# A new order of the calls on four engines in a Mamba-2 block with a quantised feed-forward

### What does this kernel compute?

```python
h = x * rsqrt(mean(x * x) + EPS) * norm_w
proj = einsum('bsd,od->bso', h, in_proj_w)            # gate | hid, B, C | dt
hBC = silu(causal_conv(proj[hBC], conv_w, conv_b))    # 4 taps
dt = softplus(dt + dt_bias)
A_cs = cumsum(-exp(A_log) * dt)                       # in each chunk
M = einsum('bcihn,bcjhn->bcijh', C, B) * exp(segsum)
Y_diag = einsum('bcijh,bcjhp->bcihp', M, hid * dt)
Y_off = einsum('bclhn,bchpn,bhcl->bclhp', C, prev_states, exp(A_cs))
y = (Y_diag + Y_off + Dp * hid) * silu(gate)
y = y * rsqrt(mean over the group of y * y + EPS) * gnorm_w
x = layernorm(x + x + einsum('bsd,od->bso', y, out_proj_w))
x = layernorm(x + (silu(x @ gate_w) * (x @ up_w)) @ down_w)
```

### What does the change do?

The functions, their waits, their operations and their buffers stay. What changes is the list of calls at the end of the programs of TensorE, ScalarE, VectorE and GpSimd; the DMA queue's list stays. The list of TensorE from `y_from_state(g7, 1)` on, with the whole feed-forward, is unchanged. The diff, cut to the head, a piece of the body and the end:

```diff
 # TensorE
             item(0, 1)
+            steps(0)
             item(0, 2)
-            steps(0)
...
             hid_tokens(0, 2)
+            scores(0)
             item(1, 2)
+            hid_tokens(0, 4)
             item(1, 3)
-            hid_tokens(0, 4)
             hid_tokens(0, 5)
             item(1, 4)
+            hid_tokens(0, 6)
+            decay_logs(0, 0)
             item(1, 5)
-            scores(0)
-            hid_tokens(0, 6)
             hid_tokens(0, 3)
+            decay_logs(0, 1)
             hid_tokens(0, 7)
-            item(1, 6)
-            decay_logs(0, 0)
-            decay_logs(0, 1)
             decay_logs(0, 2)
             decay_logs(0, 3)
+            item(1, 6)
...
 # ScalarE
             split_unit(0)
-            split_unit(1)
             h_hi(0)
             h_hi(1)
             h_hi(2)
             h_hi(3)
+            split_unit(1)
+            w_dt_hi()
+            decay_rates()
             split_unit(2)
-            w_dt_hi()
...
+            hi("o", g7, 3)
+            y_hi(g7, 0)
+            square(g7)
+            y_hi(g7, 1)
             ffn_hi(5)
             ffn_hi(6)
-            hi("o", g7, 3)
-            y_hi(g7, 0)
-            y_hi(g7, 1)
             ffn_hi(7)
-            square(g7)
...
 # VectorE
             mean_square_x(1)
+            x_normed(0)
+            own_doubled()
+            x_normed(1)
             mean_square_x(2)
-            x_normed(0)
             mean_square_x(3)
-            x_normed(1)
             x_normed(2)
-            own_doubled()
             x_normed(3)
...
             y_lo(g7, 0)
-            y_lo(g7, 1)
             scaled(8)
             mean_square(g7)
+            y_lo(g7, 1)
+            ffn_lo(6)
             scaled(9)
...
 # GpSimd
             x_rstd(1)
+            triangle()
             x_rstd(2)
             x_rstd(3)
-            rows_picked()
             split_unit(0)
+            w_dt_lo()
+            triangles_bf16()
+            identity_bf16()
             split_unit(1)
+            pick_heads(0)
             split_unit(2)
-            w_dt_lo()
-            pick_heads(0)
             split_unit(3)
```

More of the change, by code:

```diff
@@ L866, in _ @@
             item(1, 9)
+            item(1, 10)
+            y_diag(0, 0)
             y_from_state(0, 0)
             hid_tokens(1, 0)
-            item(1, 10)
             hid_tokens(1, 1)
@@ L872, in _ @@
             item(1, 11)
-            y_diag(0, 0)
             item(2, 0)
             y_diag(0, 1)
+            item(2, 1)
             y_channels(0, 0)
-            item(2, 1)
             decay_logs(1, 0)
+            item(2, 2)
+            scores(1)
             hid_tokens(1, 2)
-            item(2, 2)
-            hid_tokens(1, 4)
-            scores(1)
             item(2, 3)
             decay_logs(1, 1)
+            hid_tokens(1, 4)
+            decay_logs(1, 2)
+            hid_tokens(1, 5)
             item(2, 4)
@@ L887, in _ @@
             project_out(0, 1)
-            hid_tokens(1, 5)
             y_channels(0, 1)
-            decay_logs(1, 2)
+            item(2, 5)
             decay_logs(1, 3)
             states(1, 0)
-            item(2, 5)
             item(2, 6)
             item(2, 7)
+            y_from_state(1, 0)
+            hid_tokens(1, 3)
+            project_out(0, 2)
             hid_tokens(1, 6)
[L897 to L900, removed]
             item(2, 8)
             item(2, 9)
+            project_out(0, 3)
+            hid_tokens(1, 7)
+            hid_tokens(2, 0)
             item(2, 10)
-            hid_tokens(2, 0)
-            y_from_state(1, 0)
+            y_diag(1, 0)
             states(1, 1)
-            y_diag(1, 0)
             hid_tokens(2, 1)
@@ L957, in _ @@
             item(4, 2)
+            decay_logs(3, 2)
             item(4, 3)
-            decay_logs(3, 2)
+            states(3, 0)
             y_channels(2, 1)
-            states(3, 0)
             item(4, 4)
+            item(4, 5)
             decay_logs(3, 3)
-            item(4, 5)
+            project_out(2, 0)
             hid_tokens(3, 5)
-            project_out(2, 0)
             project_out(2, 1)
             item(4, 6)
+            hid_tokens(3, 6)
             item(4, 7)
+            project_out(2, 2)
+            project_out(2, 3)
             y_from_state(3, 0)
             hid_tokens(3, 3)
-            project_out(2, 2)
-            project_out(2, 3)
             item(4, 8)
-            hid_tokens(3, 6)
             item(4, 9)
             item(4, 10)
+            hid_tokens(3, 7)
+            hid_tokens(4, 0)
             y_diag(3, 0)
-            hid_tokens(4, 0)
             item(4, 11)
-            hid_tokens(3, 7)
             item(g5, 0)
             hid_tokens(4, 1)
+            states(3, 1)
             hid_tokens(4, 2)
-            states(3, 1)
             item(g5, 1)
+            scores(4)
+            y_diag(3, 1)
+            y_from_state(3, 1)
             y_channels(3, 0)
-            scores(4)
-            y_from_state(3, 1)
-            y_diag(3, 1)
             item(g5, 2)
+            hid_tokens(4, 4)
             decay_logs(4, 0)
-            hid_tokens(4, 4)
             item(g5, 3)
+            decay_logs(4, 1)
             y_channels(3, 1)
-            decay_logs(4, 1)
             decay_logs(4, 2)
+            decay_logs(4, 3)
             item(g5, 4)
@@ L1032, in _ @@
             item(g6, 4)
+            hid_tokens(g5, 5)
             decay_logs(g5, 1)
+            project_out(4, 0)
+            y_channels(4, 1)
             decay_logs(g5, 2)
+            item(g6, 5)
             decay_logs(g5, 3)
-            y_channels(4, 1)
-            project_out(4, 0)
             project_out(4, 1)
-            hid_tokens(g5, 5)
-            item(g6, 5)
             item(g6, 6)
             item(g6, 7)
+            project_out(4, 2)
+            hid_tokens(g5, 3)
             hid_tokens(g5, 6)
-            hid_tokens(g5, 3)
-            project_out(4, 2)
+            states(g5, 0)
             project_out(4, 3)
-            states(g5, 0)
+            item(g6, 8)
             hid_tokens(g5, 7)
-            item(g6, 8)
+            hid_tokens(g6, 0)
             item(g6, 9)
-            hid_tokens(g6, 0)
             item(g6, 10)
-            hid_tokens(g6, 1)
             states(g5, 1)
             y_diag(g5, 0)
+            hid_tokens(g6, 1)
+            y_from_state(g5, 0)
             item(g6, 11)
-            y_from_state(g5, 0)
+            item(g7, 0)
             y_diag(g5, 1)
             y_from_state(g5, 1)
-            item(g7, 0)
+            scores(g6)
             item(g7, 1)
+            y_channels(g5, 0)
             hid_tokens(g6, 2)
-            scores(g6)
-            y_channels(g5, 0)
             item(g7, 2)
@@ L1069, in _ @@
             decay_logs(g6, 1)
+            hid_tokens(g6, 5)
+            item(g7, 4)
             decay_logs(g6, 2)
-            item(g7, 4)
+            states(g6, 0)
             project_out(g5, 0)
+            item(g7, 5)
+            y_channels(g5, 1)
+            hid_tokens(g6, 6)
             decay_logs(g6, 3)
-            y_channels(g5, 1)
-            states(g6, 0)
-            hid_tokens(g6, 5)
             project_out(g5, 1)
-            item(g7, 5)
-            hid_tokens(g6, 6)
             item(g7, 6)
@@ L1425, in _ @@
             silu(0, "h3")
-            hi("p", 0, 7)
+            silu_gate(0, 0)
             hi("p", 1, 0)
-            silu_gate(0, 0)
+            silu(0, "B")
             tap(0, "h6")
+            silu(0, "C")
             hi("p", 1, 1)
-            hi("p", 1, 3)
[L1432 to L1436, removed]
+            split_bc(0)
+            silu(0, "h4")
+            tap(0, "h7")
+            silu(0, "h5")
@@ L1437, in _ @@
+            weights()
+            hi("p", 1, 3)
             silu_gate(0, 1)
+            silu(0, "h6")
+            x2_hi(0, 0)
+            tap(1, "h0")
+            silu(0, "h7")
             hi("p", 1, 2)
-            tap(1, "h0")
-            x2_hi(0, 0)
+            tap(1, "h1")
             x2_hi(0, 1)
[L1442 to L1445, removed]
             silu(1, "h0")
+            hi("p", 1, 4)
+            hi("p", 1, 6)
@@ L1474, in _ @@
+            silu(1, "B")
             m_hi(0, 1)
-            state_hi(0, 0)
-            state_hi(0, 1)
+            silu(1, "C")
+            silu_gate(1, 0)
             hi("p", 2, 0)
             hi("p", 2, 1)
+            tap(1, "h6")
+            m_hi(0, 2)
             hi("o", 0, 1)
[L1480 to L1485, removed]
+            tap(1, "h7")
+            x2_hi(1, 0)
             m_hi(0, 3)
-            tap(1, "h7")
@@ L1505, in _ @@
             decays(1, 0)
+            x2_hi(1, 2)
             tap(2, "h3")
+            hi("p", 2, 4)
+            hi("p", 2, 6)
+            tap(2, "B")
             decays(1, 1)
-            hi("p", 2, 6)
+            square(0)
+            hi("o", 0, 2)
+            y_hi(0, 1)
+            tap(2, "C")
             m_hi(1, 0)
-            x2_hi(1, 2)
```

(277 more changed lines are left out.)

773 lines of the change are left out of this document (349 added, 424 removed).

### What did one profiled run look like?

The page is one execution under the profiler, slowest core; times in us unless marked ns, Lnnn a source line. Parts: engine busy times, 40 slices in busy tenths (PEclk is TensorE's granted clock), DMA queues, the critical chain, the costliest instruction groups (busy, mean ns, idle before and its releaser), DMA issues.

```text
span 461.5 us, 8651 instructions; the slowest of 8 cores (454.3 to 461.5 us)
## 1 busy us (share of the span) xinstructions
PE 433.2 (94%) x2914; PEld 238.6 (52%) x2914; DVE 377.9 (82%) x642; ACT 379.0 (82%) x610; POOL 370.3 (80%) x248
## 2 busy tenths in 40 slices
PE   2899989999999999999999999999999999759995
PEld 2364554564554554555555555555555554428682
DVE  3379997889888988997789778988888899866784
ACT  4589899799998988889989999999889988725351
POOL 6878779986879888698998699978997999954250
PEclk9999999999999999999999999999999999997998
DMA  7825943764484447154575354535553353175210
GB/s 211 292 70 173 258 129 100 253 180 133 142 269 140 136 130 232 53 175 153 180 238 172 113 162 149 189 118 174 173 184 108 130 177 98 45 193 185 91 50 23
DMA packets 24379, 71.33 MB, mean 155 GB/s; under 512 B 6147, under 2 KB 6957, under 8 KB 24336
## 3 DMA queue, kind: packets, MB, share of 16 engines
q1 hardware_dynamic: 24336, 70.78, 48.6%
HBM read 70.09 MB, written 0.67 MB: 153 GB/s over the span
## 4 chain that ended last, share of the span: by engine, by line
PE 72%; DVE 8%; ACT 6%; issue 5%; POOL 5%; DMA 3%; SPq 1%; POOLq 0%; ACTq 0%; DVEq 0%
PE bank L479 20%; PE bank L481 20%; PE bank L480 20%; PE bank L604 4%; DMA wst<-w_in 3%; DVE hid L1930 3%; POOL wr L2784 3%; ACT wr L1168 2%; PE bank L740 2%; PE bank L579 1%; PE bank L658 1%; PE bank L493 1%; PE bank L497 1%; PE bank L500 1%; POOL x L2800 1%
## 5 line engine op out<-in xcount | busy, mean ns | idle before, releaser
L2784 POOL TENSOR_TENSOR wr<-wst,wr 128x1024 bf16<-128x1024 f32 x104 | 223.3, 2166 | 27.7 <-ACT wr L1168 27.6
L1930 DVE SCALAR_TENSOR_TENSOR hid<-bank,cparam,hid 128x511 f32<-128x511 f32 (+2 forms) x192 | 141.2, 745 | 23.3 <-ACT hid L1197 19.8
L1168 ACT ACTIVATE wr<-wst 128x1024 bf16<-128x1024 f32 x104 | 106.1, 1052 | 5.1 <-DMA wst<-w_in 3.8
L479 PE MATMUL bank<-hT,wr 128*128 128x512 bf16 (+1 forms) x304 | 108.9, 363 | 1.3 <-DVE hid L1930 0.6
L480 PE MATMUL bank<-hT,wr 128*128 128x512 bf16 (+1 forms) x304 | 109.0, 362 | 0.0
L481 PE MATMUL bank<-hT,wr 128*128 128x512 bf16 (+1 forms) x304 | 108.9, 362 | 0.0
L2800 POOL TENSOR_TENSOR x<-x2f,x 128x512 bf16<-128x512 f32 x48 | 56.3, 1181 | 11.9 <-ACT x L1270 11.9
L1197 ACT ACTIVATE hid<-bank,cparam 128x512 f32<-128x512 f32 x64 | 49.6, 776 | 18.4 <-PE bank L481 12.9
L479 PEld LDWEIGHTS bank<-hT,wr 128*128 128x128 bf16 x304 | 29.7, 98 | 34.1 <-DVE hid L1930 3.2
L481 PEld LDWEIGHTS bank<-hT,wr 128*128 128x128 bf16 x304 | 29.7, 98 | 32.1
L480 PEld LDWEIGHTS bank<-hT,wr 128*128 128x128 bf16 x304 | 29.7, 98 | 28.9
(11 more groups left out here) (282 smaller groups left out, 948.8 us busy)
## 6 DMA issues: line engine op xcount, KB each, us to landing
wst<-w_in SPq DMA_DIRECT2D x72, 512.0 KB, 4.6
wst<-w_out SPq DMA_DIRECT2D x32, 512.0 KB, 4.5
fst<-wgu SPq DMA_DIRECT2D x8, 512.0 KB, 6.8
wst<-wgu SPq DMA_DIRECT2D x6, 512.0 KB, 4.2
fw<-sgu SPq DMA_DIRECT2D x4, 512.0 KB, 7.9
wst<-wdn SPq DMA_DIRECT2D x4, 512.0 KB, 5.6
fst<-wdn SPq DMA_DIRECT2D x3, 512.0 KB, 6.3
hid<-x SPq DMA_DIRECT2D x4, 256.0 KB, 4.3
```

The costliest lines, as they stand in the source:

```text
L479: pe.matmul(out_ap, a_hi, b_hi, start=first, stop=False)
L1168: act.activation(wr[:, 0, n % RS, :], wst[:, r % RW, :], ACT.Copy).then_inc(S["act_Wh"], 1)
L1930: dve.scalar_tensor_tensor(out=o, in0=src, scalar=cparam[:, g, i, 3 - d:4 - d], in1=o, op0=ALU.mult, op1=ALU.add).then_inc(S[("dve_tap1", ...
L2784: pool.tensor_tensor(wr[:, 1, n % RS, :], wst[:, RAW_AT["unit", n] % RW, :], wr[:, 0, n % RS, :], ALU.subtract).then_inc(S["pool_Wl"], 1)
```

### What were the times without the change?

| | |
|---|---|
| time, median of 3 (lowest to highest) | 462.2 us (461.59 to 462.82) |
| span of the profiled execution (slowest core; the cores take 454.3 to 461.5) | 461.5 us |
| TensorE busy | 433.2 us (94%), 2914 matmuls |
| VectorE, ScalarE, GpSimd busy | 377.9, 379.0, 370.3 us |
| chain that ended last: TensorE, VectorE, ScalarE, GpSimd, issue | 72, 8, 6, 5, 5% of the span |
| TensorE waited for the gated product yt (L2043) | 1.8 us, twice |

### What did the forecast say?

TensorE was taken to bound the kernel, busy for 433 of 461.5 us, so only its 28.3 us of waiting could be won. The sum was 462.2 - 0.9 - 1.5 + 0.5 = 460.3 us, range 457.5 to 463.5 us.

### Faster or slower?

New time over old: 1.0167, so slower.

The changed kernel took 470.33 us (median) beside 462.03 us for the kernel before: a ratio of 1.0167, with a 95% interval from 1.0142 to 1.0193. It is slower by 7.7 us by that ratio, where 460.3 us was predicted. The medians of some kernels hold one execution in which the cores of a die ran slower (517.95 us here, 469.8 us being the median of the other three), and the ratios leave such executions out. The profiled execution spans 466.5 us on its slowest core (core 3); the eight cores take 462.7 to 466.5 us.

What follows compares the result with a forecast made beforehand.

Steps and rivals of the forecast that it cites:

- less some 0.5 us for new waits: Body: some 0.5 us lost, as strictly ordered queues put many VectorE and ScalarE calls ahead of others that TensorE needs.
- counted nothing for the tail: Tail, TensorE's 1.8 us wait for the gated product: no change; the second half is needed only after 12 matmuls, 2.6 us.
- 1.5 us from the body's waits: Body, 60 to 400 us: scores, decay logarithms and out-projections nearer their inputs save a third to half of 4.5 us idle.
- 0.9 us at the head: Head: with ScalarE's split of the second weight unit behind the four activations, they start some 0.9 us earlier; 0.9 us gained.
- The warning that was given: VectorE, groups from 36 us: one waiting call holds up convolutions, each of eight groups loses about 0.3 us; 464 us.
- The chance of 0.23 for a slower kernel: Whole kernel: chance 0.23 of slower by over 0.3%, beside 0.48 for faster by over 0.3% and 0.29 for within 0.3%.

### Why was the prediction wrong?

**The main cause.** The change made the kernel slower by 7.7 us, and most of it, 6.3 us, comes from one helper of five short calls on VectorE, `scale_parts`, which the new order moved out of a gap of GpSimd to a stretch where GpSimd splits weights. There the five calls took 5.4 us in place of 1.5: two of them, of 0.25 and 0.33 us, lasted 2.07 and 2.14 us, as long as one weight split on GpSimd (2.12 us). The convolution that frees TensorE's next bank stood right behind, and TensorE waited 3.25 us for it. The old kernel with this one call moved late took 469.98 us (ratio 1.0166, the whole change 1.0167). The changed kernel with the call in its late place, but written as calls that GpSimd does not stretch (it leaves out the second and third parts of the scales), took 464.26 us (ratio 1.0030). So the meeting with GpSimd, and not the place in the queue, is worth 6.3 us, the difference of the ratios 1.0167 and 1.0030. Moving the call, unaltered, to an earlier gap of GpSimd gave back 3.9 us (465.91 us), as that place brought a wait of its own, 0.76 us, and more cores lost clock at the next wait.

**What the 6.3 us consist of.** On the slowest core of the profiled execution the wait is half of it, and the clock the other half. After the wait, TensorE's matmuls of 512 columns started 0.43 us apart in place of 0.216. Three stretches of the changed kernel's slowest core, with the clock as the third column from the right, show it:

```profile
141.60:144.70 3.10, 0.00 (x0) 0.00 (x0) 2.96 (x7) 2.49 (x3) 2.56 (x3) 0.88 0.68 242
144.80:150.80 6.00, 6.00 (x15) 2.14 (x16) 3.27 (x5) 0.68 (x2) 2.88 (x2) 0.50 0.59 182
150.80:156.00 5.20, 5.20 (x28) 2.64 (x27) 4.27 (x8) 4.61 (x11) 3.56 (x3) 1.00 0.00 0
```

TensorE, busy up to then, fell idle for 3.25 us (the first row lies inside that) and was then granted half of its clock, 1.2 of 2.4 GHz, for the 6.0 us of the second row, all of them busy. Half of those 6.0 us is lost, 3.0 us, and with the wait of 3.25 us that is 6.25 us on this core. Set matmul beside matmul with the kernel whose calls are not stretched, core 1 falls behind by 3.4 us at the wait and by 6.1 to 6.2 us once the clock is back, and that lag stays to 400 us. Other cores lost less to the clock: core 7 fell behind by 3.4 us at the wait and by nothing after it, and lost 1.7 us to the clock at the next wait. A busy share of 100% hides this; the clock and the starts tell it.

**The step that failed: "less some 0.5 us for new waits".** The prediction allowed 0.5 us for calls that now stand ahead of others in VectorE's and ScalarE's queues. It priced a call by its old duration, and a wait by its length alone. One moved call cost a wait of 3.25 us and a fall of the clock. A second, the low half of feed-forward unit 0, took 3.16 us in place of 1.21 beside a split, and TensorE waited 2.58 us soon after. With `scale_parts` in the earlier gap, putting this one back as well took the kernel from 465.91 to 465.06 us, a gain that the intervals do not separate. Putting back the order of VectorE, ScalarE and GpSimd in the last out-projection and the feed-forward too took it to 463.32 us; there one low half had taken 3.03 us in place of 1.22. The prediction had counted nothing for the tail, looking only at whether the last split product would be ready in time. The sign that a duration does not move with its call stood in the trace of the kernel before: of four low halves of the same size on VectorE one took 1.21 us and another 2.14 us (the numbers are the shortest, the middle and the longest in ns).

```profile
L2092 DVE TENSOR_TENSOR fw<-fst,fw x4: 1212/1644/2139, 161.4 to 305.4; 128x1024 bf16<-128x1024 f32 x4
```

**The step that failed second: 1.5 us from the body's waits.** TensorE was idle for 4.5 us in three stretches of the body, and a third of it was credited to the new order. It did not come. With the two calls and the order of the last out-projection and the feed-forward put back, the kernel still took 463.32 us, a ratio of 1.0015, while its head is worth 0.9978 by itself. If the two add up, what is left of the new order costs 0.37%, 1.7 us (1.0015 less 0.9978), even without the worst of the meetings (the two intervals, 1.0001 to 1.0029 and 0.9960 to 0.9996, do not meet). From 60 to 395 us TensorE was idle for 3.0 to 4.3 us in the kernel before and for 5.3 to 5.9 us in this one, on the six cores whose matmul records are complete. This kernel's waits show new ones in place of old:

```profile
PE bank L479 <- DVE sth L1999: 1.2, 1, 1.2
...
PE bank L479 <- POOL wr L2784: 0.9, 2, 0.5
PE bank L479 <- ACT gate L1223: 0.8, 1, 0.8
```

The last, for the gate, belongs to the repair and not to the new order: it stands in all three kernels that were run with `scale_parts` at the earlier place, and neither in the changed kernel nor in the one with the call late and not stretched. So up to 0.8 of the 1.7 us is the repair's. Which of the moves in the body causes the others was not tried.

**The step that held: 0.9 us at the head.** ScalarE's split of the second weight unit stood ahead of the input that TensorE waited for. The old kernel with the new head alone took 461.97 us beside 462.6, ratio 0.9978 (0.9960 to 0.9996), 1.0 us less by the ratio, and TensorE's wait at its first item fell from 1.8 to 0.3 us on the slowest core. That the size fits so well is in part luck: the interval runs from 0.2 to 1.9 us, and the 1.8 us was near the longest of eight cores, the shortest being 0.3 us.

**The warning that was given had the wrong size.** The prediction named a held-up convolution as the strongest way to a slower kernel, with 0.3 us in each of eight groups and 464 us. It came in one group, behind two instructions that grew sixfold and eightfold, and with a fall of the clock after the wait. The chance of 0.23 for a slower kernel was given to a mechanism near to this one; the meeting with GpSimd is in no part of the prediction.

**Which calls meet.** In these traces the calls of VectorE that grow beside GpSimd read two operands in on-chip memory (L2108, L2092), or are casts there (L2107, L2109, L2111). The convolution taps, with one operand in a matmul bank, kept 0.73 to 0.75 us throughout, and a call with one input that also sums along the row kept 0.33 us beside a split. GpSimd can be the one that pays: a split took 3.12 us in place of 2.14 when it met a product with two operands in on-chip memory (SBUF) on VectorE. The Trainium skill, page "SBUF — State Buffer", section "Who interferes with whom", states that VectorE and GpSimd share a pair of ports, that an instruction with two inputs in SBUF contends with a GpSimd instruction that reads SBUF, and that the loser blocks for the whole of the other's instruction. The ends of the stretched calls in the old kernel with the one call moved late agree with that: they lie within 0.2 us of the end of a call of GpSimd (143.36 beside 143.26, 147.28 beside 147.18). It also states that copies and casts can contend, but not the form that writes out its accumulator; 2.07 us for the cast and 0.33 us for the accumulating form agree.

### What carries over to other kernels?

Before a call on VectorE is moved, look at what GpSimd does at its new time: a call with two operands in on-chip memory, or a cast there, is priced at its own duration only in a gap of GpSimd, and beside it at up to GpSimd's duration for each instruction. Chains of very short calls suffered most here, 1.5 us growing to 5.4 and 5.96 us, since each of them can wait for a whole instruction of the other engine. An instruction whose duration differs from place to place in the trace of before is the sign to look for. In a kernel that TensorE bounds at full clock, count a wait of some 3 us up to twice, for the clock can fall behind it (3.25 us of wait and 3.0 us of clock here), and keep work that nobody waits for, such as the feed-forward's scales here, away from the calls that free TensorE's banks.

### What did the runs show of the hardware that was not expected?

- An elementwise call of 168 elements took 2.14 us on VectorE in place of 0.33 while GpSimd ran splits of 2.12 us. The same elements in a call that also sums took 0.33 us beside the same splits.
- The same wait did not cost every core the same clock. After the 3.25 us of idle time, in one execution and at one place of the program, core 3 shows a granted clock of 0.70 from 140 to 150 us and core 0 a clock of 1.00:

```profile
140.00:150.00 10.00, 6.75 (x34) 3.17 (x33) 9.51 (x13) 6.26 (x9) 8.11 (x5) 1.00 0.64 204
...
140.00:150.00 10.00, 6.75 (x23) 2.68 (x21) 7.93 (x11) 3.84 (x5) 7.14 (x4) 0.70 0.67 215
```

  Both are busy for 6.75 us, but core 0 starts 34 matmuls and core 3 only 23. Core 7 stands at 1.00 too, and the other five at 0.73 to 0.85. At the second wait, of 2.58 us, cores 0 and 7 fell to 0.88 from 176 to 190 us, and so did cores 4 and 5; core 3 kept 1.00.
